# Keys of a linear attention: features raised on four row quarters of TensorE, sums taken on four column quarters, three groups of tokens in flight

## The chip, the cores and the metric

The program runs on one core of one Trainium2 chip. The metric is the device time of one execution in microseconds (us), the median of several. The core has five engines that run side by side and meet at semaphores: TensorE (PE, with its weight loads shown apart as PEld), VectorE (DVE), ScalarE (ACT), GpSimd (POOL) and SyncE (SP), which issues the DMAs. TensorE reads its operands from SBUF and writes to PSUM, of which there are eight banks of 512 f32 columns on 128 partitions. The page of the profile calls TensorE's granted clock PEclk, in tenths of full speed; its two levels are 1.2 and 2.4 GHz.

## The reference

The program is a model of two layers on 4096 tokens of 256 numbers, all in f32. The part that matters is the first one, the keys' half of a linear attention with 16 heads of 16 numbers and 64 features a head:

```python
x = layernorm(x)                    # without gain and offset here
k, v = x @ w_k.T, x @ w_v.T         # per head: 16 numbers of a token
k_f = elu(einsum('bhnd,hdf->bhnf', k, proj)) + 1.0
kv = einsum('bhnf,bhnd->bhfd', k_f, v)     # 64 x 16 per head, over all tokens
k_sum = sum(k_f, axis=2)                   # 64 per head, over all tokens
```

elu(z) + 1 is computed as max(z, 0) + exp(-relu(-z)). After it come the queries' half, a mixture of experts, a feed-forward part, a latent attention, two layers of window attention and two more feed-forward parts.

## The kernel before

`program` calls one function after another. Each opens a `Frame`, whose end is a barrier of all engines, so that no stage overlaps the next. The change touches `linear_attention_keys` alone, the first large stage.

The stage goes over 8 groups (NG) of 512 tokens, each of 4 subtiles (SUB) of 128 tokens, in a hardware loop (`Fori`) of 4 rounds of two groups. For a group, VectorE takes mean and variance (`stats` L211, `mv` L215), GpSimd the root (`ve` L198, `rstd` L200), and VectorE writes the normalized tokens `xn` (L221). SyncE stores `xn` and loads the next tokens. TensorE turns `xn` (8 transposes of 128x128, L302, into PSUM `tr`), ScalarE copies that to `xnT` (L258), SyncE stores it too. TensorE then makes the keys `kp` in two halves of 128 numbers (L309, 4 matmuls of 512 columns), which ScalarE copies to `kT` (L263).

Then come the subtiles, one at a time. For each, TensorE makes the values `vp` (L314) and the features (L322: for each of two halves of the heads one matmul of all 128 rows with a projection matrix `projbd` that is zero outside of the blocks of 16 by 64 of the heads, 512 columns), into `fp` or, on odd subtiles, `tr`. ScalarE takes relu(-z) (`below` L269) and the exponential (`ez` L272), and VectorE puts max(z, 0) + ez into `kf` (L237). At last TensorE adds up (L287): for each of 8 pairs of heads, the 128 features of the pair are the stationary operand, and the 34 columns of `v1` (two heads of 16 values and a column of ones, from which `k_sum` comes) are the moving one. The sums of all tokens stay in the PSUM bank `kv`.

Nothing of the next group is begun ahead: TensorE's order is written by hand, group by group,

```python
for s in range(SUB):
    ...values and features of subtile s...
    if s:
        sums(g, s - 1)
sums(g, SUB - 1)
```

and VectorE normalizes the next group only when it has made the last features of this one.

An f32 matmul shows in the trace as two records, each with a weight load of its own. So 4 matmuls have 8 records.

Three other stages hold the same kinds of instruction as the new code. The queries' half (`linear_attention_queries`) already raises its features on quarters of TensorE's rows (L633) and sums on quarters of its columns (L645, L650), with 512 columns each. The window attention has f32 transposes and matmuls of 128 and 256 columns, whole (L2381, L2356, L2407), on half of the columns (L2393) and on half of the rows (L2370). The latent attention (L1760, L1762) has the shortest matmuls, bf16 with 49 columns.

Of the kernel before, what the change touches and what calls it, by code (L numbers as in the profile page):

```python
# [9 lines left out]
ALU = mybir.AluOpType  # L10
# [97 lines left out]
def linear_attention_keys(nc, x, w_qkvT, projbd, kvbd, ident, xn_d, xnT_d):  # L108

    with Frame(nc, "keys") as f:  # L110
# [3 lines left out]
        stats = f.sb("stats", [P, 2, SUB, 6])  # L114
        mv = f.sb("mv", [P, 2, SUB, 2])
        ve = f.sb("ve", [P, 2, SUB])
        half = f.sb("half", [P, SUB])
        eps = f.sb("eps", [P, SUB])
        rstd = f.sb("rstd", [P, 2, SUB])
# [16 lines left out]
        x_used = f.sem("x_used")  # L136
        stats_done = f.sem("stats_done")
        pace = f.sem("pace")
# [14 lines left out]
        kv_done = f.sem("kv_done")  # L153
        stored = [f.sem(f"stored{u}") for u in range(2)]
# [3 lines left out]

        def features(s):

            return fp if s % 2 == 0 else tr

        xg, xng = tiles(x), tiles(xn_d)
        xnTg = xnT_d.rearrange("(c p) (g n) -> g p c n", p=P, n=GROUP)

        @block.sync
        def _(sp):
            sp.dma_start(wkv[:, :, :], rows(w_qkvT[:, D:3 * D])).then_inc(weights, 16)
            sp.dma_start(xin[:, 0, :, :], xg[0]).then_inc(loaded[0], 16)
            with sp.Fori(0, NG // 2) as i:  # L170
                for u in range(2):
                    g = 2 * i + u


                    sp.wait_ge(x_used, g + 1)
                    sp.dma_start(xin[:, 1 - u, :, :], xg[(g + 1) % NG]).then_inc(loaded[1 - u], 16)

                    sp.wait_ge(xn_done, 4 * g + 4)
                    sp.dma_start(xng[g], xn[:, u, :, :]).then_inc(stored[u], 16)
                    sp.wait_ge(xnT_done, 4 * g + 4)  # L180
                    sp.dma_start(xnTg[g], xnT[:, u, :, :]).then_inc(stored[u], 16)
            sp.wait_ge(loaded[0], 16 * (NG // 2 + 1))
            for u in range(2):
                sp.wait_ge(stored[u], 32 + 32 * (NG // 2))

        @block.gpsimd
        def _(pool):
            nc.gpsimd.memset(half[:, :], -0.5).then_inc(prepared, 1)
            nc.gpsimd.memset(eps[:, :], EPS).then_inc(prepared, 1)
            nc.gpsimd.memset(zeros[:, :], 0.0).then_inc(prepared, 1)  # L190
            nc.gpsimd.memset(v1[:, :, :, :], 1.0).then_inc(prepared, 1)
            pool.wait_ge(prepared, 4)
            with pool.Fori(0, NG // 2) as i:
                for u in range(2):
                    g = 2 * i + u

                    pool.wait_ge(var_done, 4 * g + 4)
                    nc.gpsimd.tensor_tensor(ve[:, u, :], mv[:, u, :, 1], eps[:, :], ALU.add).then_inc(var_eps, 1)  # L198
                    pool.wait_ge(var_eps, g + 1)
                    nc.gpsimd.tensor_tensor(rstd[:, u, :], ve[:, u, :], half[:, :], ALU.pow).then_inc(rstd_done, 1)  # L200

        @block.vector
        def _(dve):
            dve.sem_inc(x_used, 1)
            nc.vector.memset(kvbd[:, :, :], 0.0).then_inc(kv_cleared, 1)
            with dve.Fori(0, NG // 2) as i:
                for u in range(2):
                    g = 2 * i + u
                    dve.wait_ge(loaded[u], 16 * i + 16)
                    for s in range(SUB):  # L210
                        nc.vector.bn_stats(stats[:, u, s, :], xin[:, u, s, :]).then_inc(stats_done, 1)  # L211
                    dve.wait_ge(stats_done, 4 * g + 4)
                    dve.sem_inc(pace, 1)
                    for s in range(SUB):
                        nc.vector.bn_aggr(mv[:, u, s, :], stats[:, u, s, :]).then_inc(var_done, 1)  # L215

                    dve.wait_ge(var_done, 4 * g + 4)
                    dve.wait_ge(rstd_done, g + 1)
                    dve.wait_ge(stored[u], 32 * i + 32)
                    for s in range(SUB):  # L220
                        last = nc.vector.tensor_scalar(xn[:, u, s, :], xin[:, u, s, :], mv[:, u, s, 0:1],  # L221
                                                       rstd[:, u, s:s + 1], ALU.subtract, ALU.mult)
                        last.then_inc(xn_done, 1)
                    dve.wait_ge(xn_done, 4 * g + 4)
                    dve.sem_inc(x_used, 1)
                    if u == 0:
                        dve.wait_ge(prepared, 4)
                    for s in range(SUB):

                        dve.wait_ge(vp_done, 4 * g + s + 1)  # L230
                        dve.wait_ge(kv_done, 4 * g + s + 1)
# [17 lines left out]
        def _(act):  # L249
            for u in range(2):  # L250
                act.sem_inc(stored[u], 32)
# [2628 lines left out]
```

## Time and profile before

| | before |
|---|---|
| median of 3 runs | 5077.28 us (5070.97 to 5084.08) |
| profiled execution | 5078.82 us, of which 5077.0 us are the span |
| PE busy | 4356.4 us (86%), 33986 matmul records |
| DVE, ACT, POOL busy | 2555.0 (50%), 2694.5 (53%), 2467.1 us (49%) |
| mean granted clock | 0.912 |
| HBM | 46 GB/s over the span |

Busy shares are averages over stages that have different limits. Since a barrier stands between stages, a stage is read by itself: its first and last instruction, and what its engines wait for in between.

### The profile page before, as it was taken

The page shows a single profiled execution, that of the slowest core. Times are in us where ns is not written, and L with a number is a line of the kernel's source. Part 1 is how long each engine was busy: PE and PEld are TensorE (multiplying, and loading weights), DVE is VectorE, ACT ScalarE, POOL GpSimd, SP SyncE. Part 2 cuts the span into 40 slices and gives each one's busy share as a digit, 9 for nine tenths or more (in the row PEclk, how much of TensorE's full clock was granted, in tenths as well). Part 3 has the DMA queues.
Part 4 walks back from the last instruction along what each step waited for, and adds up shares of the span by engine and source line. Part 5 has one row for each costly group of instructions (what it writes and reads, how often), then busy time and mean ns, then how long its engine had stood idle before and what let it go on. Part 6 is the DMA issues. An engine that isn't in the chain of part 4 may idle for free. (4 is left out here: it accounts for less than half of the span.)

```text
span 5077.0 us, 93349 instructions
## 1 busy us (share of the span) xinstructions
PE 4356.4 (86%) x33986; PEld 2694.3 (53%) x33986; DVE 2555.0 (50%) x6997; ACT 2694.5 (53%) x4704; POOL 2467.1 (49%) x2048
## 2 busy tenths in 40 slices
PE   7965898964459999999999999985999798999799
PEld 4532444642216666666666666654666454666455
DVE  2356443337734444444444444413888432888532
ACT  3343001213328888888888888862777411677511
POOL 0013001324408998999998999992222231222242
PEclk8887898986659999999999999987999899999899
DMA  1111111223340221111111111105111111111211
GB/s 63 45 53 54 58 50 62 74 65 130 116 62 8 30 31 23 23 23 23 23 23 23 23 23 23 23 13 171 35 37 34 54 50 56 37 38 35 67 53 46
DMA packets 294630, 238.71 MB, mean 47 GB/s; under 512 B 105769, under 2 KB 278089, under 8 KB 290889
## 3 DMA queue, kind: packets, MB, share of 16 engines
q1 hardware_dynamic: 294216, 233.27, 19.4%
q8 instruction: 252, 4.13, 0.4%
q14 instruction: 162, 1.32, 0.1%
HBM read 156.12 MB, written 76.68 MB: 46 GB/s over the span
## 5 line engine op out<-in xcount | busy, mean ns | idle before, releaser
L1561 POOL TENSOR_TENSOR mla_low<-mla_prob 128x896 bf16<-128x896 f32 (+2 forms) x1152 | 1699.4, 1504 | 219.6 <-ACT mla_prob L1667 196.4
L1667 ACT ACTIVATE mla_prob<-mla_scores 128x1024 f32<-128x1024 f32 (+2 forms) x1152 | 1094.9, 956 | 273.0 <-PE mla_scores L1738 215.9
L1578 DVE CUSTOM_DVE_ANT_0 mla_larger<-mla_mx,mla_above 128x512 f32<-128x512 f32 (+1 forms) x1152 | 718.2, 632 | 870.6 <-PE mla_mx L1701 795.3
L1760 PE MATMUL mla_op<-mla_vs,mla_prob 128*128 128x49 bf16 x7104 | 659.4, 187 | 54.4 <-DMA mla_kd<-kd_d 26.5
L1657 ACT ACTIVATE mla_above<-mla_md 128x512 f32<-128x512 f32 x1024 | 610.7, 596 | 153.2 <-PE mla_md L1691 63.9
L1738 PE MATMUL mla_scores<-mla_qs,mla_ks 99*128 99x512 bf16 (+3 forms) x2304 | 678.6, 369 | 5.8 <-ACT mla_prob L1667 5.8
L1762 PE MATMUL mla_op<-mla_vs,mla_low 128*128 128x49 bf16 x7104 | 648.9, 185 | 0.0
L1760 PEld LDWEIGHTS mla_op<-mla_vs,mla_prob 128*128 128x128 bf16 x7104 | 540.0, 98 | 166.6 <-POOL mla_low L1561 36.7
L1762 PEld LDWEIGHTS mla_op<-mla_vs,mla_low 128*128 128x128 bf16 x7104 | 471.9, 98 | 198.7 <-issue 5.6
L2089 POOL TENSOR_TENSOR win_rn<-win_ssm,win_half 128x16 f32<-128x16 f32 x64 | 186.3, 2910 | 678.5 <-DVE win_ssm L2115 678.5
L1701 PE MATMUL mla_mx<-mla_ks,mla_qs 96*128 96x512 bf16 (+1 forms) x1152 | 413.9, 378 | 61.3 <-DVE mla_mpart L1587 35.3
L1685 PE MATMUL mla_md<-mla_kd,mla_qs 96*128 96x512 bf16 (+1 forms) x1152 | 419.7, 376 | 45.8 <-DMA mla_kd<-kd_d 44.9
L1757 PE MATMUL mla_op<-mla_vf,mla_prob 128*128 128x17 f32 x2688 | 445.0, 267 | 0.0
L2314 PE MATMUL win_qkv<-win_wqkv,win_hT 128*128 128x512 f32 x768 | 371.9, 608 | 6.4 <-ACT win_hT L2228 3.6
L1757 PEld LDWEIGHTS mla_op<-mla_vf,mla_prob 128*128 128x128 f32 x2688 | 377.2, 194 | 0.0
L2266 ACT ACTIVATE win_prob<-win_sc,win_bias,win_rq 128x256 f32<-128x256 f32 x512 | 282.0, 564 | 32.2 <-DVE win_bias L2179 32.2
L1701 PEld LDWEIGHTS mla_mx<-mla_ks,mla_qs 96*128 96x128 bf16 x1152 | 110.1, 98 | 317.1 <-DVE mla_mpart L1578 150.9
L828 PE MATMUL moe_ep<-moe_we,moe_xnT 128*128 128x512 f32 x512 | 249.5, 644 | 9.8 <-DVE moe_acc L800 9.8
L1738 PEld LDWEIGHTS mla_scores<-mla_qs,mla_ks 99*128 99x128 bf16 x2304 | 232.9, 127 | 30.6 <-ACT mla_prob L1667 9.1
L2604 DVE SCALAR_TENSOR_TENSOR ff_hid<-ff_up,ff_b1c,ff_gate 128x512 f32<-128x512 f32 x96 | 71.9, 749 | 294.4 <-PE ff_up L2686 261.3
L2170 DVE CUSTOM_DVE_ANT_0 win_sc<-win_sc,win_mask 128x256 f32<-128x256 f32 x512 | 201.5, 455 | 34.5 <-PE win_sc L2370 34.5
L2274 ACT ACTIVATE win_probT<-win_sc 128x512 f32<-128x512 f32 x256 | 146.9, 600 | 117.7 <-PE win_sc L2381 117.7
(269 smaller groups left out, 7288.8 us busy)
## 6 DMA issues: line engine op xcount, KB each, us to landing
qk_d<-latent_part SPq DMA_DIRECT2D x32, 384.0 KB, 2.6
mla_qs<-qk_d SPq DMA_DIRECT2D x96, 128.0 KB, 6.8
mla_ks<-qk_d SPq DMA_DIRECT2D x96, 128.0 KB, 6.8
win_tab<-in_tables SPq DMA_DIRECT2D x64, 128.0 KB, 2.2
mid_d<-win_y SPq DMA_DIRECT2D x64, 128.0 KB, 1.7
ff_h<-mid_d SPq DMA_DIRECT2D x32, 256.0 KB, 4.1
ff_x<-mid_d SPq DMA_DIRECT2D x16, 512.0 KB, 5.1
v_d<-latent_vpart SPq DMA_DIRECT2D x8, 784.0 KB, 4.2
```

The source lines that it names most:

```text
L1561: nc.gpsimd.tensor_tensor(low[:, n % RING, 0:w], x, high(x), ALU.subtract).then_inc(low_done, 1)
L1578: last = nc.vector.tensor_tensor_reduce(larger[:, at:at + w], mx[:, at:at + w], above[:, k % 2, at:at + w], 1.0, -3e38, ALU.add, ALU.max, ...
L1657: nc.scalar.activation(above[:, k % 2, :], md[:, :], ACT.Relu).then_inc(above_done, 1)
L1667: nc.scalar.activation(prob[:, n % RING, 0:width(n)], score_banks[n % 2][:, 0:width(n)], ACT.Exp, scale=float(HD1) ** -0.5).then_inc(p_don ...
L1685: last = nc.tensor.matmul(md[:, at:at + w], qs[0:DEPTH, h % 2, P * i:P * i + P], kd[0:DEPTH, h % 2, HALF_GROUP * g:HALF_GROUP * g + w], st ...
L1701: last = nc.tensor.matmul(mx[:, at:at + w], qs[0:DEPTH, h % 2, P * i:P * i + P], keys, start=True, stop=True)
L1738: last = nc.tensor.matmul(score_banks[n % 2][:, col:col + w], ks[0:FULL, h % 2, P * k:P * k + P], qs[0:FULL, h % 2, GROUP * c + q0:GROUP * ...
L1757: last = nc.tensor.matmul(o[:, 0:VW], prob[:, n % RING, col + x:col + x + P], vf[:, h % 2, k, :], start=False, stop=False, skip_group_chec ...
L1760: nc.tensor.matmul(o, high(prob[:, n % RING, col + x:col + x + P]), vs[:, h % 2, k, :], start=n == first_of[c] and j == 0 and x == 0, stop ...
L1762: last = nc.tensor.matmul(o, low[:, n % RING, col + x:col + x + P], vs[:, h % 2, k, :], start=False, stop=n == last_of[c] and j == 1, skip ...
L2266: nc.scalar.activation(prob[:, g, k, :], sc[:, 2 * g + e, 2 * P * j:2 * P * j + 2 * P], ACT.Exp, bias=bias[:, g, k:k + 1], scale=rq[:, t % ...
L2314: last = nc.tensor.matmul(qkv[:, b, :], hT[:, c, :], wqkv[:, c, INNER * b:INNER * b + INNER], start=c == 0, stop=c == DC - 1)
```

## The change

`linear_attention_keys` is written anew.

- **Features.** A pair of heads takes 32 rows of `kT`. Instead of one matmul over 128 rows with zeros in it, there are four over 32 rows each (`raise_features`): row quarter r holds pair r, its stationary operand is 32 rows of `kT` by 128 tokens, its moving one the 128 columns of `projbd` that are not zero there, and each quarter has a PSUM bank of its own, `fp[:, r]`. The work goes by halves of two subtiles: 16 matmuls of 128 columns.
- **Sums.** The operands change places (`add_up`): 32 columns of `v` (two heads) are stationary, the 128 features of the pair move, and pair r of a half of the heads writes to partitions 32r to 32r+31 of `kv`. The counts (`k_sum`) are no longer a 17th column but 8 matmuls of 256 columns with a stationary 128x32 of ones. A half has 16 matmuls of 128 columns and 8 of 256. At the end VectorE copies `kv` out, TensorE turns it (4 transposes), and VectorE puts it into `kvbd`.
- **Steps on 512 columns.** `xnT` and `v` are copied out in pieces of 512 columns instead of 256. ScalarE has 20 instructions of 512 columns a group (it had 18 and 4 of 256), VectorE 2 copies instead of 4.
- **Order.** The loops are written out, and each engine works on up to three groups in turn. In TensorE's step g stand the sums of group g-3, the second half of the features of g-2, the keys, values and first half of the features of g-1, and the transposes of g. There are 11 steps for TensorE, 10 for ScalarE, 13 for VectorE. `xin`, `xn`, `xnT`, `kT` have two buffers, `v` and `kf` one for each half of a group; `stats`, `mv`, `ve`, `rstd`, `below`, `ez`, `fp`, `tr`, `kp`, `vp` have one.
- **Loads.** The first tokens are loaded ahead of the weights, and further groups as soon as `xn` of two groups before is written; one load fewer.

```diff
-        kT = f.sb("kT", [P, DC, GROUP])
-        below = f.sb("below", [P, 2, 2, GROUP])
-        ez = f.sb("ez", [P, 2, 2, GROUP])
-        kf = f.sb("kf", [P, 2, 2, GROUP])
-        v1 = f.sb("v1", [P, 2, H0, VW])
-        zeros = f.sb("zeros", [P, PAIRS * 2 * VW])
-        tr = f.psum("tr", [P, 2, 512])
-        kp = f.psum("kp", [P, 1, 512])
-        vp = f.psum("vp", [P, 2, 512])
-        fp = f.psum("fp", [P, 2, 512])
+        kT = f.sb("kT", [P, 2, DC, GROUP])
+        below = f.sb("below", [P, 4, 512])
+        ez = f.sb("ez", [P, 4, 512])
+        kf = f.sb("kf", [P, 2, 4, 2, DC, P])
+        v = f.sb("v", [P, 2, 2, D])
+        ones = f.sb("ones", [P, SIDE])
+        zeros = f.sb("zeros", [P, 512])
+        total = f.sb("total", [P, 512])
+        tr = f.psum("tr", [P, 512])
+        kp = f.psum("kp", [P, 512])
+        vp = f.psum("vp", [P, 512])
+        fp = f.psum("fp", [P, 4, 512])
         kv = f.psum("kv", [P, 512])
...
+            sp.dma_start(xin[:, 0, :, :], xg[0]).then_inc(loaded[0], 16)
             sp.dma_start(wkv[:, :, :], rows(w_qkvT[:, D:3 * D])).then_inc(weights, 16)
-            sp.dma_start(xin[:, 0, :, :], xg[0]).then_inc(loaded[0], 16)
-            with sp.Fori(0, NG // 2) as i:
-                for u in range(2):
-                    g = 2 * i + u
-
-
-                    sp.wait_ge(x_used, g + 1)
-                    sp.dma_start(xin[:, 1 - u, :, :], xg[(g + 1) % NG]).then_inc(loaded[1 - u], 16)
-
-                    sp.wait_ge(xn_done, 4 * g + 4)
-                    sp.dma_start(xng[g], xn[:, u, :, :]).then_inc(stored[u], 16)
-                    sp.wait_ge(xnT_done, 4 * g + 4)
-                    sp.dma_start(xnTg[g], xnT[:, u, :, :]).then_inc(stored[u], 16)
-            sp.wait_ge(loaded[0], 16 * (NG // 2 + 1))
+            sp.dma_start(xin[:, 1, :, :], xg[1]).then_inc(loaded[1], 16)
+            for g in range(NG):
+                u = g % 2
+                sp.wait_ge(xn_done, SUB * g + SUB)
+                if g + 2 < NG:
+                    sp.dma_start(xin[:, u, :, :], xg[g + 2]).then_inc(loaded[u], 16)
+                sp.dma_start(xng[g], xn[:, u, :, :]).then_inc(xn_stored[u], 16)
+                sp.wait_ge(xnT_done, 2 * g + 2)
+                sp.dma_start(xnTg[g], xnT[:, u, :, :]).then_inc(xnT_stored[u], 16)
...
+            for g in range(NG + 5):
+                take_v(g - 4, 1)
+                features(g - 4, 1, (0, 1, 2, 3))
+                normalize(g - 1)
+                features(g - 3, 0, (0,))
+                take_v(g - 3, 0)
+                features(g - 3, 0, (1, 2, 3))
+                statistics(g)
+
+            dve.wait_ge(sums_done, HALVES)
+            nc.vector.tensor_copy(total[:, :], kv[:, :]).then_inc(total_done, 1)
+            dve.wait_ge(turned, 1)
             dve.wait_ge(kv_cleared, 1)
-            kvv = kv[:, 0:PAIRS * 2 * VW].rearrange("p (c j w) -> p c j w", c=PAIRS, j=2)
             kvo = kvbd[:, :, :].rearrange("p c (j w) -> p c j w", j=2)
-            nc.vector.tensor_copy(kvo[0:F0, :, 0, :], kvv[0:F0, :, 0, :]).then_inc(kv_out, 1)
-            nc.vector.tensor_copy(kvo[F0:P, :, 1, :], kvv[F0:P, :, 1, :]).then_inc(kv_out, 1)
-            dve.wait_ge(kv_out, 2)
+            sums = tr[:, 0:2 * P].rearrange("p (c j d) -> p c j d", j=2, d=HD0)
+            counts = tr[:, 2 * P:4 * P].rearrange("p (c j d) -> p c j d", j=2, d=HD0)
+            for j, side in enumerate((slice(0, F0), slice(F0, P))):
+                nc.vector.tensor_copy(kvo[side, :, j, 0:HD0], sums[side, :, j, :]).then_inc(kv_out, 1)
+                nc.vector.tensor_copy(kvo[side, :, j, HD0:VW], counts[side, :, j, 0:1]).then_inc(kv_out, 1)
...
+            for g in range(NG + 2):
+                negative(g - 2, 0, 0)
+                negative(g - 2, 0, 1)
+                exponent(g - 2, 0, 0)
+                negative(g - 2, 0, 2)
+                exponent(g - 2, 0, 1)
+                negative(g - 2, 0, 3)
+                exponent(g - 2, 0, 2)
+                exponent(g - 2, 0, 3)
+                take_k(g - 1, 0)
+                negative(g - 2, 1, 0)
+                negative(g - 2, 1, 1)
+                exponent(g - 2, 1, 0)
+                negative(g - 2, 1, 2)
+                exponent(g - 2, 1, 1)
+                exponent(g - 2, 1, 2)
+                take_x(g, 0)
+                negative(g - 2, 1, 3)
+                exponent(g - 2, 1, 3)
+                take_k(g - 1, 1)
+                take_x(g, 1)
...
-            def sums(g, s):
-
-                pe.wait_ge(kf_done, 2 * (4 * g + s) + 2)
-                pe.wait_ge(v_done, 4 * g + s + 1)
-                for c in range(PAIRS):
-                    last = nc.tensor.matmul(kv[:, 2 * VW * c:2 * VW * (c + 1)],
-                                            kf[:, s % 2, c // 4, P * (c % 4):P * (c % 4) + P],
-                                            v1[:, s % 2, 2 * c:2 * c + 2, :].rearrange("p h w -> p (h w)"),
-                                            start=False, stop=True, skip_group_check=True)
-                last.then_inc(kv_done, 1)
...
-                        for c in range(2):
-                            if s >= 2:
-
-                                pe.wait_ge(kf_done, 2 * (4 * g + s) - 3 + c)
-                            nc.tensor.matmul(features(s)[:, c, :], kT[:, c, P * s:P * s + P],
-                                             projbd[:, c, :], start=True, stop=True).then_inc(fp_done, 1)
-                        if s:
-                            sums(g, s - 1)
-                    sums(g, SUB - 1)
...
+            def turn(g, h):
+                if not live(g):
+                    return
+                pe.wait_ge(xn_done, SUB * g + 2 * h + 2)
+                if 2 * g + h:
+                    pe.wait_ge(xnT_done, 2 * g + h)
+                for s in range(2):
+                    for c in range(DC):
+                        last = nc.tensor.transpose(tr[:, P * (DC * s + c):P * (DC * s + c) + P], xn[:, g % 2, 2 * h + s, P * c:P * c + P], ident[:, :])
+                last.then_inc(tr_done, 1)
+
+            def project_k(g, m):
+                if not live(g):
+                    return
+                pe.wait_ge(xnT_done, 2 * g + 2)
+                if 2 * g + m:
+                    pe.wait_ge(kT_done, 2 * g + m)
+                for c in range(DC):
+                    last = nc.tensor.matmul(kp[:, :], wkv[:, c, P * m:P * m + P], xnT[:, g % 2, c, :], start=c == 0, stop=c == DC - 1)
+                last.then_inc(kp_done, 1)
+
+            def project_v(g, p):
+                if not live(g):
+                    return
+                if 2 * g + p:
+                    pe.wait_ge(v_done, 2 * g + p)
+                for s in range(2):
+                    for c in range(DC):
+                        last = nc.tensor.matmul(vp[:, D * s:D * s + D], xnT[:, g % 2, c, P * (2 * p + s):P * (2 * p + s) + P], wkv[:, c, D:2 * D],
+                                                start=c == 0, stop=c == DC - 1, skip_group_check=True)
+                last.then_inc(vp_done, 1)
+
+            def raise_features(g, p):
+                if not live(g):
+                    return
+                pe.wait_ge(kT_done, 2 * g + 2)
+                if 2 * g + p:
+                    pe.wait_ge(kf_done, 4 * (2 * g + p))
+                for s in range(2):
+                    for c in range(DC):
+                        for r in range(4):
+                            side = slice(SIDE * r, SIDE * r + SIDE)
+                            at = P * (DC * s + c)
+                            last = nc.tensor.matmul(fp[:, r, at:at + P], kT[side, g % 2, c, P * (2 * p + s):P * (2 * p + s) + P],
+                                                    projbd[side, c, P * r:P * r + P], start=True, stop=True, skip_group_check=True)
+                            if s == 1 and c == DC - 1:
+                                last.then_inc(fp_done, 1)
+
+            def add_up(g, p):
+                if not live(g):
+                    return
+                pe.wait_ge(v_done, 2 * g + p + 1)
+                pe.wait_ge(kf_done, 4 * (2 * g + p) + 4)
+                for s in range(2):
+                    for c in range(DC):
+                        for r in range(4):
+                            side = slice(SIDE * r, SIDE * r + SIDE)
+                            pair = 4 * c + r
+                            nc.tensor.matmul(kv[side, P * c:P * c + P], v[:, p, s, SIDE * pair:SIDE * pair + SIDE], kf[:, p, r, s, c, :],
+                                             start=False, stop=True, skip_group_check=True)
+                    for r in range(4):
+                        side = slice(SIDE * r, SIDE * r + SIDE)
+                        last = nc.tensor.matmul(kv[side, 2 * P:4 * P], ones[:, :], kf[:, p, r, s, :, :].rearrange("p c n -> p (c n)"),
+                                                start=False, stop=True, skip_group_check=True)
+                last.then_inc(sums_done, 1)
+
+            for g in range(NG + 3):
+                if g == 1:
+                    pe.wait_ge(weights, 16)
+                add_up(g - 3, 0)
+                project_k(g - 1, 0)
+                add_up(g - 3, 1)
+                raise_features(g - 2, 1)
+                project_v(g - 2, 1)
+                turn(g, 0)
+                project_k(g - 1, 1)
+                project_v(g - 1, 0)
+                turn(g, 1)
+                raise_features(g - 1, 0)
+
+            pe.wait_ge(total_done, 1)
+            for c in range(4):
+                last = nc.tensor.transpose(tr[:, P * c:P * c + P], total[:, P * c:P * c + P], ident[:, :])
+            last.then_inc(turned, 1)
```

TensorE's order before, one group of the loop (kp: keys, vp: values, fp and tr: features, kv: sums; x2 is two matmuls):

```order
L302 MATMUL keys_tr<-keep_ident,keys_xn 128x128 x2
L309 MATMUL keys_kp<-keys_xnT,keys_wkv 128x512 x2
L307 ISA
L309 MATMUL keys_kp<-keys_xnT,keys_wkv 128x512 x2
L314 MATMUL keys_vp<-keys_wkv,keys_xnT 128x256 x2
L317 REGISTER_ALU
L322 MATMUL keys_fp<-layer_projbd,keys_kT 128x512 x2
L314 MATMUL keys_vp<-keys_wkv,keys_xnT 128x256 x2
L322 MATMUL keys_tr<-layer_projbd,keys_kT 128x512 x2
L284 ISA
L287 MATMUL keys_kv<-keys_v,keys_kf 128x34 x8
```

The same engine in the changed kernel, one step in the steady part, from the end of the sums of the first half on:

```order
L358 MATMUL keys_kp<-keys_xnT,keys_wkv 128x512 x2
L398 MATMUL keys_kv<-keys_kf,keys_v 32x128 x8
L402 MATMUL keys_kv<-keys_kf,keys_ones 32x256 x4
L398 MATMUL keys_kv<-keys_kf,keys_v 32x128 x8
L402 MATMUL keys_kv<-keys_kf,keys_ones 32x256 x4
L383 MATMUL keys_fp<-layer_projbd,keys_kT 128x128 x16
L368 MATMUL keys_vp<-keys_wkv,keys_xnT 128x256 x4
L348 MATMUL keys_tr<-keep_ident,keys_xn 128x128 x4
L358 MATMUL keys_kp<-keys_xnT,keys_wkv 128x512 x2
L368 MATMUL keys_vp<-keys_wkv,keys_xnT 128x256 x4
L348 MATMUL keys_tr<-keep_ident,keys_xn 128x128 x4
L383 MATMUL keys_fp<-layer_projbd,keys_kT 128x128 x16
```

Between the features of one half (L383) and those of the next there now stand 18 matmuls of values, transposes and keys, or the sums of two halves with two matmuls of keys between them, all of other halves and groups. Before, two matmuls of values and the 8 short ones of a sum stood there.

VectorE's order in the changed kernel over the same step:

```order
L241 COPY keys_v<-keys_vp 128x512
L250 SCALAR_TENSOR_TENSOR keys_kf<-keys_fp,keys_ez 128x512 x4
L232 TENSOR_SCALAR keys_xn<-keys_xin,keys_mv,keys_rstd 128x256 x4
L250 SCALAR_TENSOR_TENSOR keys_kf<-keys_fp,keys_ez 128x512
L241 COPY keys_v<-keys_vp 128x512
L250 SCALAR_TENSOR_TENSOR keys_kf<-keys_fp,keys_ez 128x512 x3
L215 BN_STATS keys_stats<-keys_xin 128x6 x4
L221 BN_AGGR keys_mv<-keys_stats 128x2 x4
```

The normalizing of a later group now stands between the features of two halves, where before it stood behind all features of the group ahead.

## Rows read from the trace of the kernel before

**Rows 1.** Windows view: busy time of each engine over the stage, then granted clock.
```profile
26.40:270.50 244.10, 220.99 (x894) 141.17 (x895) 76.53 (x183) 97.18 (x179) 8.46 (x14) 0.82 0.15 50
```

**Rows 2.** Groups of instructions on TensorE in the stage: busy us, mean ns, idle before.
```profile
L287 PE MATMUL keys_kv<-keys_v,keys_kf 128*128 128x34 f32 x512 | 68.8, 293 | 6.7 <-DVE keys_kf L237 6.6
```

**Rows 3.** Timeline: start, length, engine, line, instruction, count, idle before and releaser.
```profile
33.71 1.98 PE L309 MATMUL keys_kp<-keys_xnT,keys_wkv 128*128 128x512 f32 x4 [0.69 <-ACT keys_kT L263]
...
47.20 1.11 PE L314 MATMUL keys_vp<-keys_wkv,keys_xnT 128*128 128x256 f32 x4
...
48.15 1.88 PE L322 MATMUL keys_tr<-layer_projbd,keys_kT 128*128 128x512 f32 x4
...
49.21 0.60 ACT L269 ACTIVATE keys_below<-keys_tr 128x512 f32<-128x512 f32 x1 [1.88 <-PE keys_tr L322]
...
49.87 1.87 PE L287 MATMUL keys_kv<-keys_v,keys_kf 128*128 128x34 f32 x16
...
50.56 1.14 ACT L272 ACTIVATE keys_ez<-keys_below 128x512 f32<-128x512 f32 x2
51.22 1.29 DVE L237 SCALAR_TENSOR_TENSOR keys_kf<-keys_tr,keys_ez 128x512 f32<-128x512 f32 x2 [2.44 <-ACT keys_ez L272]
52.42 1.40 DVE L211 BATCH_NORM_STATS2 keys_stats<-keys_xin 128x6 f32<-128x256 f32 x4
...
52.56 2.77 PE L287 MATMUL keys_kv<-keys_v,keys_kf 128*128 128x34 f32 x16 [0.82 <-DVE keys_kf L237]
...
56.23 2.34 PE L302 MATMUL keys_tr<-keep_ident,keys_xn 128*128 128x128 f32 x8 [0.90 <-DVE keys_xn L221]
...
59.05 3.78 PE L309 MATMUL keys_kp<-keys_xnT,keys_wkv 128*128 128x512 f32 x4 [0.47 <-ACT keys_xnT L258]
```

**Rows 4.** Timeline of TensorE in the window attention: full and half tiles side by side.
```profile
3704.86 0.60 PE L2356 MATMUL win_qkv<-keep_ident,win_unit 128*128 128x128 f32 x4
3705.30 1.89 PE L2407 MATMUL win_tp<-win_wo,win_oT 128*128 128x256 f32 x8
3707.03 1.88 PE L2314 MATMUL win_qkv<-win_wqkv,win_hT 128*128 128x512 f32 x4
3708.75 0.38 PE L2308 MATMUL win_tp<-keep_ident,win_h 128*128 128x128 f32 x2
3709.06 1.09 PE L2393 MATMUL win_sc<-win_probT,win_v 128*64 128x128 f32 x16
3710.08 1.09 PE L2381 MATMUL win_sc<-keep_ident,win_share 128*128 128x128 f32 x8
```

**Rows 5.** Timeline of the queries stage: four row quarters at once.
```profile
295.78 1.17 PE L633 MATMUL queries_fp<-queries_qT,layer_projbd 32*128 32x512 f32 x8
...
296.87 1.98 PE L620 MATMUL queries_qp<-queries_xnT,queries_wq 128*128 128x512 f32 x4
```

**Rows 6.** Timeline of the queries stage: four column quarters at once.
```profile
321.83 1.06 PE L645 MATMUL queries_dp<-queries_qf,queries_count 128*32 128x512 f32 x8
322.72 1.04 PE L650 MATMUL queries_np<-queries_qf,queries_weigh 128*32 128x512 f32 x8
323.69 1.99 PE L662 MATMUL queries_op<-queries_wo,queries_attT 128*128 128x256 f32 x8
```

**Rows 7.** Timeline of the latent attention: the shortest spacing of matmuls.
```profile
3382.92 0.18 PE L1762 MATMUL mla_op<-mla_vs,mla_low 128*128 128x49 bf16 x1
...
3383.22 0.18 PE L1762 MATMUL mla_op<-mla_vs,mla_low 128*128 128x49 bf16 x1
```

**Rows 8.** Windows view of 300 us of the window attention.
```profile
3600.00:3900.00 300.00, 299.90 (x1968) 198.58 (x1968) 268.66 (x728) 214.83 (x563) 72.89 (x42) 1.00 0.13 38
```

**Rows 9.** Timeline: first weights, first tokens.
```profile
20.96 1.27 PE L280 MATMUL keys_kv<-keys_zeros,keep_ident 128*128 128x272 f32 x2 [20.96 <-DMA keys_wkv<-in_w_qkvT]
22.48 1.41 DVE L211 BATCH_NORM_STATS2 keys_stats<-keys_xin 128x6 f32<-128x256 f32 x4 [4.51 <-DMA keys_xin<-in_L_attn_x]
```

**Rows 10.** Timeline: the last instruction of the stage.
```profile
271.50 0.30 DVE L245 COPY layer_kvbd<-keys_kv 64x136 f32<-64x136 f32 x1
```

More of the change, by code:

```diff
@@ L190, in _ @@
             nc.gpsimd.memset(zeros[:, :], 0.0).then_inc(prepared, 1)
-            nc.gpsimd.memset(v1[:, :, :, :], 1.0).then_inc(prepared, 1)
+            nc.gpsimd.memset(ones[:, :], 1.0).then_inc(prepared, 1)
             pool.wait_ge(prepared, 4)
[L193 to L200, printed above, removed]
+            for g in range(NG):
+                pool.wait_ge(var_done, SUB * g + SUB)
+                if g:
+                    pool.wait_ge(rstd_done, g)
+                nc.gpsimd.tensor_tensor(ve[:, :], mv[:, :, 1], eps[:, :], ALU.add).then_inc(var_eps, 1)
+                pool.wait_ge(var_eps, g + 1)
+                if g:
+                    pool.wait_ge(xn_done, SUB * g)
+                nc.gpsimd.tensor_tensor(rstd[:, :], ve[:, :], half[:, :], ALU.pow).then_inc(rstd_done, 1)
@@ L202, in _ @@
         @block.vector
         def _(dve):
-            dve.sem_inc(x_used, 1)
             nc.vector.memset(kvbd[:, :, :], 0.0).then_inc(kv_cleared, 1)
[L206 to L231, printed above, removed]
-                        nc.vector.tensor_copy(v1[:, s % 2, :, 0:HD0],
-                                              vp[:, s % 2, 0:D].rearrange("p (h d) -> p h d", d=HD0)).then_inc(v_done, 1)
-                        for c in range(2):
-                            dve.wait_ge(ez_done, 2 * (4 * g + s) + c + 1)
-                            nc.vector.scalar_tensor_tensor(kf[:, s % 2, c, :], features(s)[:, c, :], 0.0, ez[:, s % 2, c, :],
-                                                           ALU.max, ALU.add).then_inc(kf_done, 1)
@@ new lines, in take_v, with features @@
+            def take_v(g, p):
+                if not live(g):
+                    return
+                dve.wait_ge(vp_done, 2 * g + p + 1)
+                if g:
+                    dve.wait_ge(sums_done, 2 * (g - 1) + p + 1)
+                nc.vector.tensor_copy(v[:, p, :, :], vp[:, :].rearrange("p (s d) -> p s d", d=D)).then_inc(v_done, 1)
+            def features(g, p, quarters):
+                if not live(g):
+                    return
+                if g and 0 in quarters:
+                    dve.wait_ge(sums_done, 2 * (g - 1) + p + 1)
+                for r in quarters:
+                    dve.wait_ge(ez_done, 4 * (2 * g + p) + r + 1)
+                    nc.vector.scalar_tensor_tensor(kf[:, p, r, :, :, :].rearrange("p s c n -> p (s c n)"), fp[:, r, :], 0.0, ez[:, r, :],
+                                                   ALU.max, ALU.add).then_inc(kf_done, 1)
@@ L248, in _ @@
+            dve.wait_ge(kv_out, 4)
         @block.scalar
         def _(act):
[L250 to L272 removed]
@@ new lines, in take_x @@
+            def take_x(g, h):
+                if not live(g):
+                    return
+                act.wait_ge(tr_done, 2 * g + h + 1)
+                if g >= 2 and h == 0:
+                    act.wait_ge(kp_done, 2 * (g - 2) + 2)
+                    act.wait_ge(vp_done, 2 * (g - 2) + 2)
+                    act.wait_ge(xnT_stored[g % 2], 16 * (g // 2))
+                nc.scalar.activation(xnT[:, g % 2, :, 2 * P * h:2 * P * h + 2 * P].rearrange("p c (s n) -> p s c n", n=P),
+                                     tr[:, :].rearrange("p (s c n) -> p s c n", c=DC, n=P), ACT.Copy).then_inc(xnT_done, 1)
@@ new lines, in _ @@
+            nc.tensor.matmul(kv[:, :], ident[:, :], zeros[:, :], start=True, stop=True)
+            def turn(g, h):
+                if not live(g):
+                    return
+                pe.wait_ge(xn_done, SUB * g + 2 * h + 2)
[5 more added lines that the diff above has]
+                last.then_inc(tr_done, 1)
@@ new lines, in add_up @@
+            def add_up(g, p):
+                if not live(g):
+                    return
+                pe.wait_ge(v_done, 2 * g + p + 1)
[12 more added lines that the diff above has]
+                last.then_inc(sums_done, 1)
```

125 lines of the change are left out of this document (65 added, 60 removed).

## The prediction

> **What bounds the kernel now.** A barrier ends every stage, so I read the stage that the change touches by itself, and a microsecond less in it is one less in the whole. It runs from the first weights and tokens at about 21 to 22.5 us [rows 9] to the copy that ends at 271.80 us [rows 10]: eight groups in 249.3 us, 31.2 us a group. The windows view shows TensorE busy for 221.0 of 244.1 us, at a mean granted clock of 0.82, ScalarE for 97.2 and VectorE for 76.5 [rows 1]. TensorE binds, but its work is poor in three ways that the timeline shows [rows 3].
>
> First, the sums. A subtile takes 1.87 us for 16 records of only 34 columns, about 0.11 us each, where 34 columns need far less: the weight loads of 128 columns pace them. There are 512 such records [rows 2]. Second, the features: 4 records of 512 columns take 1.72 us (48.15 to 49.87), though three quarters of the rows hold zeros. Third, the seam between groups. TensorE ends the third sum at about 51.7, waits for VectorE's `kf` until 52.56, and then takes 2.77 us for sums that took 1.87 before; transposes start at 56.23, behind the statistics begun at 52.42, and the first keys at 59.05 take 3.78 us against 1.98 us at 33.71. Matmuls of the same shape at half the rate are the 1.2 GHz level. So every group ends in little work and idle time, and TensorE then works for a stretch at the low level: 0.82 is 36% of the time there.
>
> **The change, part by part.** First prices at 2.4 GHz, from starts of neighbours in the window attention [rows 4]: a record of 128 columns 0.11 us (4 in 0.44), of 256 columns 0.216 (8 in 1.73), of 512 columns 0.43 (4 in 1.72). Tiles at once: 16 records of 128 columns in two column halves take 1.02 us, that is 8 x 0.109 = 0.87 and 0.15 for changing the tile shape. Four row quarters do overlap: 8 records of 512 columns take 1.09 us up to the next instruction [rows 5], 2 x 0.43 and 0.2 for the change of shape. Four column quarters too: 0.89 us [rows 6]. No row has four quarters with 128 columns. Its bounds are 0.22 us for a round of 8 records (full overlap, from the half tiles and the quarters) and 0.87 us (none). I take full overlap, since the nearest rows, on both sides in tile and in length, show it.
>
> TensorE's work for a group is then:
> - keys 8 records of 512 columns: 3.44 us, values 16 of 256: 3.46 us, transposes 16 of 128: 1.74 us, all as before in amount;
> - features: 8 rounds x 0.218 = 1.74 us (before 4 x 1.72 = 6.9 us);
> - sums: 8 rounds of 128 columns and 4 of 256, 8 x 0.218 + 4 x 0.43 = 3.46 us (before 4 x 1.87 = 7.5 us or more);
> - six changes of tile shape at 0.15 to 0.2 us: 1.1 us (bounds: 0.3 us, if most are hidden, and 2 us).
>
> The sum is 14.9 us. The other engines have to fit beside it. ScalarE has 20 instructions of 512 columns at 0.57 to 0.60 us [rows 3], 11.7 us. VectorE has 8 features and 2 copies at about 0.65 us (1.29 for two), statistics and normalizing at 1.4 us each and 0.4 for the aggregates: 9.7 us. GpSimd's root is one step ahead and stays hidden by that; if it came late, normalizing would hold up the features behind it on VectorE. The DMAs are the same 512 KB pieces, one load fewer, now issued two groups ahead; their cover is a whole step of 15 us. On SyncE's queue a load now stands ahead of the store of `xn`, which starts some 0.4 us later; nobody waits for it within two groups.
>
> A wait on TensorE holds up all that is queued behind it, here the work of other groups. The tightest loop goes through `fp`, which has one set of banks: features, relu and exp four times, `kf`, next features. From the end of the stream of matmuls it is 0.2 us to the first relu (48.15 + 2 x 0.43 = 49.01, relu at 49.21 [rows 3]), eight ScalarE instructions 4.5 us, the last `kf` 0.75 us: 5.5 us. In the first half TensorE has two sums and one half of the keys to do meanwhile, 2 x 1.73 + 1.72 + 0.6 = 5.8 us. In the second the chain has `take_x` in it, 6.05 us, against values, transposes, keys, values, transposes: 1.73 + 0.87 + 1.72 + 1.73 + 0.87 = 6.9 us and a change of shape. So TensorE stays the bound, barely in the first half, and hardly waits.
>
> Then the clock. With no seam left there is no stretch of low work between groups. In 300 us of the window attention TensorE is busy for 299.9 us with a like mixture (transposes, half tiles, full tiles), and the granted clock is 1.00 throughout [rows 8]. I take 2.4 GHz for the steady part.
>
> The ends, step by step. Tokens now come first and land near 21.0, as the first DMA did; from there to complete `xnT` it is 6.6 us (52.42 to 59.05 [rows 3]): 27.6. TensorE's step 1 (keys, first values, transposes, features) is 8.1 us at full rate; up to 33.7, where the fast level stood before, it does half of 6.1 us, and ends at 38.8. Step 2 waits 5.5 us for the first chain and then has 0.95 + 6.9 + 0.4 + 0.95: 53.5. Steps 3 to 7 are 14.9 each: 128. Step 8 lacks transposes: 141.2. Step 9 is bound by the chain, 5.5 + 0.95: 147.7. Then 5.5 for the last chain and 1.75 for the last sums: 155. The new tail (copy 0.7, four transposes 0.9, four small copies at 0.3, waits 0.5) costs 3.3: 158.3. In steps 2 and 9 TensorE idles for some 4 us, and may work at 1.2 GHz after; I add 5 us (bounds 0 and 10). The end is at 163.3 instead of 271.8: 108.5 us less. The sum is made against the profiled execution, 5078.8 us, which is 1.5 us above the median: 5078.8 - 108.5 = **4970.3 us**, rounded to 4970.
>
> **The rivals.**
> A, the forecast: bound by TensorE at 2.4 GHz, 4970 us. Chance 0.64.
>
> B, the clock still falls, for as much of the time as before (36%, mean 0.82). TensorE's 14.9 us become 18.2, 8 x 3.3 = 26 us: 4996 us. For it: the first half leaves only 0.3 us between chain and TensorE, so small waits will come. Against it: rows 8. Chance 0.15. The Trainium skill, page TensorE: Matmul & The Clock Gate, section Part 4: PE-mode transpose, says that transposes do not count as work for the clock as other matmuls do. Here the transposes are 1.74 of 14.9 us, and the 1.00 in rows 8 was granted with transposes in the mixture, so the trace speaks against a large effect.
>
> C, short records cannot be fed this fast. Full overlap needs a record every 27 ns, over 128 records of 128 columns a group. The trace has 25 ns over 12 spacings, 3382.92 to 3383.22 [rows 7], but only in such a burst; half tiles show 0.055 us. At 0.055 us the 128 records cost 7.0 instead of 3.5 us, 8 x 3.5 = 28 us: 4998 us. Chance 0.12. The same page, section Wait — 56ns, not 53.3ns?, gives about 62 ns a matmul where its sequencer decodes in software, which would make it some 38 us instead of 28 as an estimate; the 25 ns of rows 7 speak against it.
>
> D, the chain through ScalarE and VectorE binds instead. It and the features take 5.5 + 6.05 + 2 x 0.95 = 13.5 us, so it must grow by 1.4 us a group before it costs anything; at 16.5 us a group it costs 8 x 1.6 = 13 us: 4983 us. Chance 0.04.
>
> E, the other side: the quarters do not overlap with 128-column pieces, because each has two weight loads to wait for. Features are then 64 x 0.109 = 7.0 us, sums 7.0 + 32 x 0.216 = 13.9 us, a group 14.9 + 5.2 + 10.4 = 30.5 us. With ends of 35 to 40 us beside eight such groups the stage ends near 284 us: 12 us slower, 5091 us. It decides from a group of about 29 us on, an overlap of less than 1.1 instead of 4. Rows 5 and 6 speak against it. Chance 0.05, of which 0.02 for an overlap that leaves the time within 0.3%.
>
> **How the numbers follow.** The time is A's, 4970. Below, without the 5 us of low clock and with shape changes hidden (8 x 0.8 = 6 us), it would be 4959; other stages may shift by some us with the clock, so 4950. Above, B, C and D are at 4983 to 4998, with 10 us for two of them in part: 5008. That leaves out E and B with C, under 0.1. A measurement of this kernel can tell about 0.3% from no change. Faster 0.95, same 0.02, slower 0.03.
>
> **What would show it.** Right: starts of successive groups' transposes 15 us apart; 32 feature records in 0.9 to 1.1 us; a half of the sums in 1.75 to 2.0 us; TensorE over 90% busy from 55 to 140 us, with keys records 0.43 us apart throughout; relu waiting for features at most twice a group; the last copy near 163. Wrong: feature records over 50 ns apart (C or E), keys records 0.85 us apart in the steady part (B), features waiting for `kf` for more than 1 us a group (D).

## The result and the profile after

| | before | changed |
|---|---|---|
| median | 5077.73 us (4 runs, 5070.97 to 5084.08) | 4948.75 us (4 runs, 4939.97 to 4955.04) |
| ratio | | 0.9741, 95% interval 0.9726 to 0.9757 |
| profiled execution | 5078.82 us | 4946.22 us (span 4944.4) |
| end of the stage | 271.80 us | 154.02 us |
| mean granted clock | 0.912 | 0.924 |

The change is 129 us faster, where 109 were forecast, and the median lies 1.25 us below the range given. In the profiled executions the difference is 132.6 us. The stage gives 117.8 of them (271.80 against 154.02 us; 108.5 were forecast). The other 14.8 lie in stages whose code did not change.

One step of TensorE in the changed kernel, from the timeline (start, length, engine, line, instruction, matmul records), answers to [rows 3]:

```profile
82.62 0.64 PE L398 MATMUL keys_kv<-keys_kf,keys_v 128*32 128x128 f32 x16
...
84.49 1.99 PE L358 MATMUL keys_kp<-keys_xnT,keys_wkv 128*128 128x512 f32 x4
...
88.28 1.17 PE L383 MATMUL keys_fp<-layer_projbd,keys_kT 32*128 32x128 f32 x32
89.38 1.99 PE L368 MATMUL keys_vp<-keys_wkv,keys_xnT 128*128 128x256 f32 x8
91.21 0.60 PE L348 MATMUL keys_tr<-keep_ident,keys_xn 128*128 128x128 f32 x4
91.65 1.88 PE L358 MATMUL keys_kp<-keys_xnT,keys_wkv 128*128 128x512 f32 x4
...
95.62 1.17 PE L383 MATMUL keys_fp<-layer_projbd,keys_kT 32*128 32x128 f32 x32
96.73 0.65 PE L398 MATMUL keys_kv<-keys_kf,keys_v 128*32 128x128 f32 x16
```

A step is 96.73 - 82.62 = 14.1 us. The 32 records of half a group's features take 1.10 us (88.28 to 89.38): about 0.2 for the change of tile shape, and rounds of four that start 0.112 us apart, 28 ns a record. A half of the sums takes 1.87 us (82.62 to 84.49). No idle time stands in any row. The transposes have 4 records for 4 matmuls, and take 0.44 us (91.21 to 91.65): that is the prediction's first error, below.

The windows view, as in [rows 1], for the start-up, the steady part and the end:

```profile
40.00:54.40 14.40, 11.08 (x97) 8.04 (x95) 9.23 (x22) 9.83 (x19) 1.21 (x2) 0.88 0.34 103
55.00:141.00 86.00, 86.00 (x1212) 59.81 (x1204) 50.18 (x110) 63.74 (x124) 4.83 (x8) 1.00 0.28 87
141.00:154.00 13.00, 8.44 (x165) 5.92 (x156) 6.79 (x14) 5.66 (x11) 0.00 (x0) 1.00 0.01 1
```

TensorE is busy for 86.00 of 86 us at a clock of 1.00. ScalarE follows with 63.7 us. The groups view of the whole stage counts the records:

```profile
L368 PE MATMUL keys_vp<-keys_wkv,keys_xnT 128*128 128x256 f32 x128 | 31.6, 390 | 0.0
...
L348 PE MATMUL keys_tr<-keep_ident,keys_xn 128*128 128x128 f32 x64 | 11.1, 302 | 6.3 <-DVE keys_xn L232 5.5 <-ACT keys_xnT L284 0.8
```

The values have 128 records for 64 matmuls, the transposes 64 for 64.

### The profile page after: what moved, and what is told of

It reads as the page before. It is cut to its first block and busy times, and to the rows that moved or that the text cites. A ratio compares the mean times of both kernels' runs of the same rounds, so it can differ in the third digit from the quotient of the medians.

```text
span 4944.4 us, 94304 instructions
## 1 busy us (share of the span) xinstructions
PE 4234.1 (86%) x34630; PEld 2622.3 (53%) x34630; DVE 2551.8 (52%) x6984; ACT 2679.9 (54%) x4685; POOL 2467.4 (50%) x2048
## 6 DMA issues: line engine op xcount, KB each, us to landing
mla_qs<-qk_d SPq DMA_DIRECT2D x96, 128.0 KB, 6.9
mla_ks<-qk_d SPq DMA_DIRECT2D x96, 128.0 KB, 7.0
win_tab<-in_tables SPq DMA_DIRECT2D x64, 128.0 KB, 2.2
mid_d<-win_y SPq DMA_DIRECT2D x64, 128.0 KB, 1.7
```

## The experiments

The end of the stage (its last copy) is read in every trace, since it shows what the total can't: later stages scatter by more than 10 us. Each group of runs had executions of the kernel before beside it; a total is compared with their median, the last column.

| run | end of stage | step | median of the whole | before, beside it |
|---|---|---|---|---|
| before, again | 272.1 us | | 5078.5 us (10 runs) | 5082.9 us |
| changed, again | 154.5 | 14.1 | 4962.5 (5) | 5082.9 |
| `turn_twice` | 163.2 | 15.0 | 4973.0 (6) | 5082.9 |
| `idle_between` | 154.7 | | 5083.3 (12) | 5082.9 |
| `sums_adjacent` | 154.9 | 13.97 | 4949.5 (4) | 5078.8 |
| `whole_features` | 188.2 | 18.8 | 4996.6 (4) | 5071.1 |
| `wide_sums` | 179.1 | 17.8 | 4990.8 (1) | 5078.8 |
| `whole_sums` | 199.5 | 17.4 to 22.4 | 5004.9 (4) | 5071.1 |
| `order_alone` | 232.6 | 21.8 to 30.1 | 5028.9 (4) | 5071.1 |
| `tiles_alone` | 266.8 | | 5075.4 (10) | 5071.1 |

**Where do the 14.8 us outside of the stage come from?** First the kernel before, unchanged:

> The kernel before once more, for a second trace. Its changed stage must end at 271.8 us again within 1 us. The latent attention took 2015.8 us in the trace of before and 1998.7 in that of the change, which alters nothing there. If that is a matter of where the clock's low stretches fall in an execution (theory 1), this trace will have another value, anywhere from 1995 to 2020 us, with more low stretches where it is longer. If it is due to the change (theory 2), 2015.8 us again within 2 us.

and the changed kernel, unchanged:

> The changed kernel once more. The stage ends at 154.0 us again within 1 us. Latent attention: theory 1 (chance of the execution) another value from 1995 to 2020 us; theory 2 (due to the change) 1998.7 us within 2. Over five rounds theory 1 expects the time to be 118 us less than before with a few us to either side, theory 2 about 130.

Windows view over the latent attention alone, in the first trace of before, in the first of the change and in its second:

```profile
1406.40:3422.20 2015.80, 1845.92 (x22816) 1219.17 (x22816) 894.05 (x3008) 1591.78 (x2177) 1739.41 (x1317) 0.94 0.20 23
```

```profile
1287.90:3286.60 1998.70, 1827.37 (x22816) 1208.01 (x22816) 894.36 (x3008) 1590.32 (x2177) 1739.68 (x1317) 0.95 0.20 23
```

```profile
1285.80:3304.60 2018.80, 1849.30 (x22816) 1222.22 (x22816) 894.30 (x3008) 1590.92 (x2177) 1740.61 (x1317) 0.93 0.20 23
```

The same program takes 1998.7 us in one execution and 2018.8 in another, with VectorE's, ScalarE's and GpSimd's busy time alike to 1 us and only TensorE's and its clock changed. The second trace of before has 2019.1 us. So the 17 us belong to the execution, not to the change (theory 1). In the five new runs the change was 120.4 us below the kernel before (4962.47 against 5082.86; ratio 0.9768, interval 0.9740 to 0.9797, which overlaps the first), close to the stage's 117.8. The mixture of experts scatters too: 313.2 us from its first to its last instruction in the first trace of before, 300.8 to 320.4 in the other traces. What decides how often the clock falls in the latent attention is open.

A stage of 28 memsets in a row on VectorE stands between the keys and the queries:

```diff
+            for k in range(28):
+                if k:
+                    dve.wait_ge(done, k)
+                nc.vector.memset(big[:, :], 0.0).then_inc(done, 1)
...
+            idle(nc)
```

> The changed kernel with an idle stage of some 103 us (28 memsets of 128x4096 on VectorE, TensorE idle) between the keys and the queries, so that all later stages start about where they did before. If the 17 us of the latent attention are due to its earlier start (theory 2), it takes 2015.8 us here; by theory 1 its time is as scattered as in the others, and the whole is 4949 + 105 = 5054 us within 8.

The idle stage took 124 us instead of the 103 expected, so the whole took 5083 and not 5054 us. Less those 124, it is 4959, again a time of the changed kernel. Its latent attention took 2015.4 us. By itself that would fit theory 2 as well; but with the early start it took 2018.8 us in the second trace of the change, and 2012.8 to 2020.1 in the other experiments. The early start alone does not make it short: of twelve traces one has 1998.7 us.

**Does TensorE bind, and what does a transpose cost?**

```diff
-                for s in range(2):
+                for s in (0, 1, 0, 1):
```

> Each of the 64 transposes is made twice. The prediction counted two records a transpose, the trace shows one of 0.11 us. If TensorE binds the steady part (theory A) a step is 8 x 0.11 = 0.87 us longer, 15.0 instead of 14.1 us, and the stage ends 7 us later, at 161. If the chain through ScalarE and VectorE binds (theory D) the end moves by less than 2 us.

The step is 15.0 us:

```profile
89.22 0.64 PE L398 MATMUL keys_kv<-keys_kf,keys_v 128*32 128x128 f32 x16
...
97.82 1.04 PE L348 MATMUL keys_tr<-keep_ident,keys_xn 128*128 128x128 f32 x8
...
104.21 0.64 PE L398 MATMUL keys_kv<-keys_kf,keys_v 128*32 128x128 f32 x16
```

8 records more cost 0.88 us, all of it on the path, so TensorE binds with nothing to spare. The end moved by 9.2 us, 2 more than expected: 4.9 of them had come in the start-up, before the first sums (59.3 against 54.4 us).

**What do the quarters and the order bring, each alone?** Features whole again, into the same four banks:

```diff
-                        for r in range(4):
-                            last = nc.tensor.matmul(fp[:, r, at:at + P], kT[side, g % 2, c, P * (2 * p + s):P * (2 * p + s) + P],
-                                                    projbd[side, c, P * r:P * r + P], start=True, stop=True, skip_group_check=True)
...
+                        nc.tensor.matmul(fp[:, DC * s + c, :], kT[:, g % 2, c, P * (2 * p + s):P * (2 * p + s) + P],
+                                         projbd[:, c, :], start=True, stop=True).then_inc(fp_done, 1)
```

> The change with features raised as before, one matmul of 128 rows and 512 columns for each half of the heads. By full overlap of the row quarters (theory A): features cost 8 x 0.86 = 6.9 instead of 1.74 us a step, two changes of tile shape fewer, so a step goes from 14.1 to about 18.9 us and the stage ends near 193 instead of 154 us. If the quarters overlapped only in part, the step would be nearer to 14.1.

```profile
60.00:175.00 115.00, 113.75 (x908) 65.31 (x904) 51.83 (x113) 64.80 (x119) 4.82 (x8) 1.00 0.17 56
```

The step is 18.8 us and the clock 1.00, as expected: the four row quarters overlap fully. The stage ended at 188.2 us, 5 sooner than expected, since the first steps and the last grew by less than the full 4.7 us.

Sums whole again, with features stationary and 34 columns of values moving, and no transposes at the end:

```diff
-                            nc.tensor.matmul(kv[side, P * c:P * c + P], v[:, p, s, SIDE * pair:SIDE * pair + SIDE], kf[:, p, r, s, c, :],
...
-                        last = nc.tensor.matmul(kv[side, 2 * P:4 * P], ones[:, :], kf[:, p, r, s, :, :].rearrange("p c n -> p (c n)"),
...
+                        last = nc.tensor.matmul(kv[:, 2 * VW * pair:2 * VW * (pair + 1)], kf[:, p, r, s, c, :],
+                                                v[:, p, H0 * s + 2 * pair:H0 * s + 2 * pair + 2, :].rearrange("p h w -> p (h w)"),
```

> The change with the sums as before (features stationary, 34 columns moving, no turning at the end). 128 records at 0.11 us are 7.1 us (14 us would be 0.22 us a record at the low clock) instead of 3.5 us a step, two changes of shape fewer, so a step of 17.4 us at the fast clock and, with a shorter tail, an end near 178 us. If records of 34 columns are too little work for the clock, it falls, and a step takes 20 us or more.

Four of the five full steps took 20.7 to 22.4 us, the branch in which the clock falls. In the step shown first, keys run at full speed (1.96 us) and, a few us on, features and values at half (2.09 and 3.78 us, against 1.17 and 1.99 at full speed). In the fifth step, from 139.32 on, nothing runs at half speed, and it took 17.4 us:

```profile
98.00 3.76 PE L394 MATMUL keys_kv<-keys_v,keys_kf 128*128 128x34 f32 x32
101.59 1.96 PE L356 MATMUL keys_kp<-keys_xnT,keys_wkv 128*128 128x512 f32 x4
...
107.32 2.09 PE L381 MATMUL keys_fp<-layer_projbd,keys_kT 32*128 32x128 f32 x32
109.34 3.78 PE L366 MATMUL keys_vp<-keys_wkv,keys_xnT 128*128 128x256 f32 x8
...
118.66 3.76 PE L394 MATMUL keys_kv<-keys_v,keys_kf 128*128 128x34 f32 x32
...
139.32 3.76 PE L394 MATMUL keys_kv<-keys_v,keys_kf 128*128 128x34 f32 x32
...
156.75 3.76 PE L394 MATMUL keys_kv<-keys_v,keys_kf 128*128 128x34 f32 x32
```

TensorE never idles meanwhile. Over 115 us, most of it steady steps:

```profile
60.00:175.00 115.00, 115.00 (x935) 94.07 (x933) 47.85 (x107) 60.36 (x114) 4.83 (x8) 0.87 0.16 54
```

**Is it the few columns?** Against `whole_sums`, the moving operand of each sum was widened from 34 to 136 columns:

```diff
-                        last = nc.tensor.matmul(kv[:, 2 * VW * pair:2 * VW * (pair + 1)], kf[:, p, r, s, c, :],
-                                                v[:, p, H0 * s + 2 * pair:H0 * s + 2 * pair + 2, :].rearrange("p h w -> p (h w)"),
+                        last = nc.tensor.matmul(kv[:, 0:8 * VW], kf[:, p, r, s, c, :],
+                                                v[:, p, H0 * s + 8 * (pair // 4):H0 * s + 8 * (pair // 4) + 8, :].rearrange("p h w -> p (h w)"),
```

> The run with the sums as before in the new order (its stage ended at 199.5 us, granted clock 0.87 though TensorE was busy throughout), but each matmul of the sums moves 136 columns instead of 34; all pairs add into the same 136 columns, so the sums themselves are not those of the reference. The weight loads stay the same and pace a record at 0.11 us. If it is the few columns that let the clock fall (theory N), the clock stays at 1.00, a step takes 17.3 to 17.8 us instead of 20.7, and the stage ends near 178 us, though more is computed. If the fall has another cause (theory O), the stage ends at 199 us or later.

```profile
60.00:175.00 115.00, 115.00 (x1057) 97.65 (x1056) 54.06 (x116) 66.43 (x126) 4.84 (x8) 1.00 0.16 52
```

The stage ends 20 us earlier with four times the columns. TensorE is busy for 115.0 of 115 us in both, and the granted clock is 0.87 with 34 columns and 1.00 with 136. At full speed 32 records take 3.59 us with 34 columns and 3.81 with 136, so a wide record is 6% longer and not, as was expected, equally long. All five full steps took 17.8 us, against 20.7 to 22.4 in four of five with 34 columns. So the low clock came with the narrow sums and not with idle time: theory N. It did not come in every step with them; why the fifth step of `whole_sums` kept the full clock is not shown, and the wide sums have one execution only.

Both undone, only the order kept:

> Whole features and whole sums, in the new order: what the order alone brings. At the fast clock a step has 3.4 (keys) + 3.5 (values) + 0.9 (transposes) + 6.9 + 7.1 = 21.8 us and no change of shape, so the stage ends near 214 us, 58 of the 118 us gained. If the clock also falls here, 25 us a step and an end near 240.

It ends at 232.6 us, between the two cases, with a clock of 0.88 over the same window (ratio 0.9903, 0.9868 to 0.9938). Two of its five full steps took 21.8 us, as forecast for the fast clock, and the other three 23.5 to 30.1. And the quarters without the order: on each engine one group is ended before the next, on TensorE by

```diff
-            for g in range(NG + 3):
...
+            for g in range(NG):
...
+                project_k(g, 0)
+                project_k(g, 1)
+                project_v(g, 0)
+                raise_features(g, 0)
+                project_v(g, 1)
+                raise_features(g, 1)
+                add_up(g, 0)
+                add_up(g, 1)
```

> The quarters of the change, but one group after the other on every engine (statistics, transposes, keys, then each half's values, features, then both sums). By the chain: statistics to xn 4, transposes and copies 2.4, keys 4.3, values 1.7, features 1.1, chain 5.5, features 1.1, chain 5.5, sums 1.9 us make 27.5 at the fast clock, some 3 more where it falls, so 30 us a group and an end near 262 us: tiles alone bring some 10 of the 118 us. If the tiles were the main thing, the end would be near 200.

It ends at 266.8 us, 5 later than expected (ratio 1.0002, 0.9987 to 1.0016): no gain that the total shows.

```profile
60.00:175.00 115.00, 83.14 (x754) 50.42 (x756) 37.38 (x84) 41.41 (x78) 3.62 (x6) 0.72 0.14 48
```

In the same window the kernel before is busy for 105.3 us at a clock of 0.82. Here TensorE has less work and idles for 32 of 115 us instead of 10, and at 0.72 the clock is lower: what the quarters save turns into waiting and slower matmuls. The order alone gives 39 us, the quarters alone 5, both together 118: the quarters pay once the order has taken the serial chain off TensorE's path.

**The price of a change of tile shape.**

```diff
                 add_up(g - 3, 0)
+                add_up(g - 3, 1)
                 project_k(g - 1, 0)
-                add_up(g - 3, 1)
```

> The change with the two sums of a step side by side and the keys after them, so that one change of tile shape out of six goes. By the prediction's price of 0.15 to 0.2 us a change, a step takes 13.95 us instead of 14.11 and the stage ends 1.3 us earlier; the whole time shows no difference beyond its scatter. If a change of shape costs nothing and the 1.1 us between 14.1 and the sum of the records is something else, a step stays at 14.11.

A step took 13.97 us (84.04 to 98.01), 0.14 less, as expected. The stage ended at 154.9, no earlier: in step 2 the clock stayed low for longer (the values took 3.78 us, against 2.54 in the changed kernel), so the first sums began at 56.1 instead of 54.4 us, and the six shorter steps won back only 0.8 of those 1.7 us. No gain shows in the total.

## Why the prediction was right and wrong

| point | forecast | measured |
|---|---|---|
| first features end | 38.8 us | 39.2 |
| step 2 ends | 53.5 | 54.4 |
| step | 14.9 | 14.1 |
| steps 3 to 7 end | 128.0 | 125.0 |
| step 8 ends | 141.2 | 138.2 |
| step 9: last features end | 147.7 | 144.5 |
| last copy | 158.3, and 5 for the clock | 154.0 |
| later stages | unchanged | 14.8 us less in this execution |

- **What failed.** The mechanism held: TensorE binds, at full speed, in steps without waits. Terms of the sum did not. In the profiled execution the forecast is 24.1 us too long: 9.3 in the stage, of which the transposes are 4 and the allowance for a low clock most of the rest, and 14.8 in the later stages, which were put at nothing ("a microsecond less in it is one less in the whole"). With the stage alone put right the forecast would be 4961 us, still inside the range. It is the term for the later stages that carried the time out of it, and that term is scatter of the execution: by the second set of runs, 120.4 us below before, the time would be some 4957 us, inside the range too.
- **TensorE's work.** In a full step of the loop the term that failed is "transposes 16 of 128: 1.74 us". An f32 transpose has one record, not two as other f32 matmuls have; a step has 8 records, 0.87 us. It could have been read off [rows 3], whose row at 56.23 has 8 records for the 8 transposes of a group. Over five full steps this is 4 of the 9.3 us. Step 8, forecast as 14.9 less transposes, came out right since the error cancels there. All other terms hold: 3.44, 3.46, 1.74, 3.46 and 1.1 us for six changes of shape make 14.1 with the right transposes.
- **The ends.** The 5 us added for a low clock were too much. In step 2 it did fall (32 feature records in 2.09 us, values in 2.54), which lost 1.5 us, or 3.1 in the trace of `sums_adjacent`; at the end it did not (clock 1.00, and the last features took 1.17 us, as in the steady part). The tail took 2.2 us from its first copy, not 3.3.
- **The clock.** No fall in the steady part was right, but the reason given, the seam between groups alone, was half of it. The seam is enough, as `tiles_alone` shows without narrow sums; but with the narrow sums the clock falls too, without any idle time. The kernel before had both. Rival B, which feared small waits, did not come: there are none.
- **The chain.** That it does not bind was right, in part by luck. By the sum it was 0.3 us shorter than TensorE's work in the first half and 0.85 in the second; with the transposes put right, the second 6.9 us are 6.05 and a change of shape, against a chain of 6.05. But the chains were shorter than forecast as well: from the end of a half's features to its last `kf` 5.1 us (82.62 to 87.71), while TensorE works for 5.7 (to 88.28), and in the other half 5.6 (89.38 to 94.95) against 6.2 (to 95.62). So some 0.6 us are to spare in each, and rival D did not come.
- **Rivals C and E.** Records follow each other every 27 to 28 ns, so short records are fed in time, and quarters of 128 columns overlap four times. (The 38 us under C come with 25 ns a record; with the sum's own 27 ns they are 36.)
- **The range.** Its lower edge left 9 us for everything outside of the sum. One unchanged stage alone differs by 20 us between two executions, and medians of the changed kernel over two sets of runs by 14 us (4948.75 and 4962.47). The spread of the three runs of before, 13 us, hinted at this.

## What to carry to other kernels

Tiling the array is worth little while a serial chain through other engines holds TensorE up (here 5 us alone, with the order 79 more than the order by itself); price the two together, by TensorE's own work a step against the longest chain through a single-buffered PSUM region. Where two operands can change places, consider letting the long side move: here the stationary side shrank from 128 columns to 32, and the clock stayed at 1.00 where with 34 moving columns it was 0.87. Count records in the rows of the operation itself, transposes apart from matmuls, before multiplying, and compare a stage's end between traces rather than totals where another stage scatters.

## What the runs showed of the hardware

- With TensorE busy 115.0 of 115 us, the granted clock was 0.87 with sums of 34 columns and 1.00 with 136, at 0.112 and 0.119 us a record at full speed. With 34 columns one full step of five ran wholly at full speed.
- Four row quarters and four column quarters of 128 columns overlap fully: rounds of four records start 0.11 us apart, as single records do. One change of tile shape removed from a stream that never idles saved 0.14 us; the six of a step take 1.1 us together.
- f32 transposes of 128x128 have one record of 0.11 us each, and the clock stayed at 1.00 even with 16 of them in a step.
- The latent attention took 1998.7 and 2018.8 us in two executions of one program, at mean clocks of 0.95 and 0.93, with the busy time of VectorE, ScalarE and GpSimd alike within 1 us.
